# Down products of a Strassen feed-forward layer in another order, with moved sums, stores and deviation guesses

**Profiler page.** One profiled execution on the slowest core, in us unless ns is written; L12 is line 12 of the kernel. 1 busy time (PEld: TensorE's weight loads), 2 busy tenths in 40 slices (PEclk: granted clock), 3 DMA queues, 4 the chain that ended last, 5 costly groups with the idle time before them and its releaser, 6 DMA issues.

```text
span 2725.1 us, 36129 instructions; the slowest of 8 cores (2679.2 to 2725.1 us)
## 1 busy us (share of the span) xinstructions
PE 2473.9 (91%) x11585; PEld 1123.4 (41%) x11585; DVE 1518.2 (56%) x1821; ACT 772.5 (28%) x1158; POOL 654.7 (24%) x1144
## 2 busy tenths in 40 slices
PE   2786955689998999999998999999999999999998
PEld 1343422234443444444443444444444444444443
DVE  3643532456764336666665336776675336666675
ACT  1432211133531322412531222312442222401320
POOL 3781434422342001212332001122332001210210
PEclk9898977799999999999999999999999999999999
DMA  9873666568777245448768236457768336436634
GB/s 214 219 189 88 197 167 158 156 215 264 221 218 195 38 101 210 163 165 258 239 202 207 54 82 221 151 186 229 257 205 200 73 84 201 170 141 218 223 139 169
DMA packets 248647, 482.85 MB, mean 177 GB/s; under 512 B 144528, under 2 KB 157840, under 8 KB 246928
## 3 DMA queue, kind: packets, MB, share of 16 engines
q1 hardware_dynamic: 217744, 406.08, 47.1%
q0 software_dynamic: 11520, 32.51, 7.6%
q10 hardware_dynamic: 19200, 41.95, 4.7%
HBM read 411.05 MB, written 68.42 MB: 176 GB/s over the span
## 4 chain that ended last, share of the span: by engine, by line
PE 78%; DMA 10%; DVE 4%; issue 3%; POOL 2%; ACT 1%; SPq 1%; ACTq 0%; DVEq 0%; POOLq 0%
PE psP L598 21%; PE psS L598 15%; PE psP L697 11%; PE psS L697 11%; PE psP L556 8%; PE psS L521 4%; PE psP L563 4%; PE psP L532 3%; DMA wr<-scr_gu 2%; DMA acc<-w_out 2%; DMA acc<-w_dn 2%; DMA out<-acc 1%; DMA wr<-x_in 1%; DVE mx L794 1%; PE psS L532 1%
## 5 line engine op out<-in xcount | busy, mean ns | idle before, releaser
L830 DVE SCALAR_TENSOR_TENSOR tmp<-psP,tmp 128x1024 f32<-128x1024 f32 x288 | 352.8, 1225 | 444.8 <-PE psP L598 325.7
L598 PE MATMUL psS<-xs,wr 128*128 128x512 bf16 x2304 | 528.6, 379 | 5.4 <-ACT h L969 5.4
L598 PE MATMUL psP<-xn,wr 128*128 128x512 bf16 x1536 | 374.4, 388 | 109.3 <-DVE h L854 87.8
L473 POOL TENSOR_TENSOR h<-tmp,sil 128x512 bf16<-128x512 f32 x96 | 111.1, 1157 | 1298.9 <-ACT sil L1004 1298.9
L830 DVE SCALAR_TENSOR_TENSOR tmp<-psS,tmp 128x1024 f32<-128x1024 f32 x288 | 351.0, 1219 | 46.2 <-PE psS L598 44.5
L598 PE MATMUL psP<-xs,wr 128*128 128x512 bf16 x1536 | 367.5, 382 | 0.0
L598 PEld LDWEIGHTS psS<-xs,wr 128*128 128x128 bf16 x2304 | 225.2, 98 | 277.9 <-issue 6.8
L598 PEld LDWEIGHTS psP<-xn,wr 128*128 128x128 bf16 x1536 | 151.4, 99 | 299.8 <-issue 127.5
L556 PE MATMUL psP<-xn,h 128*128 128x512 bf16 x1024 | 241.5, 397 | 36.1 <-DVE acc L929 20.6
L598 PEld LDWEIGHTS psP<-xs,wr 128*128 128x128 bf16 x1536 | 151.7, 99 | 186.9 <-issue 10.5
L794 DVE TENSOR_REDUCE mx<-psS 128x1 f32<-128x128 f32 (+7 forms) x64 | 82.6, 1290 | 259.6 <-PE psS L523 259.6
(11 more groups left out here) (111 smaller groups left out, 2477.4 us busy)
## 6 DMA issues: line engine op xcount, KB each, us to landing
wr<-scr_gu SPq DMA_DIRECT2D x192, 896.0 KB, 6.7
wr<-scr_dn SPq DMA_DIRECT2D x112, 896.0 KB, 6.5
acc<-x_t ACTq DMA_DIRECT2D x32, 1024.0 KB, 19.3
out<-acc SPq DMA_DIRECT2D x32, 1024.0 KB, 10.1
xst<-x_in SPq DMA_DIRECT2D x48, 512.0 KB, 7.4
scr_gu<-xs SPq DMA_DIRECT2D x24, 640.0 KB, 4.5
h<-w_qkv POOLq DMA_DIRECT2D x12, 1024.0 KB, 15.4
scr_dn<-acc SPq DMA_DIRECT2D x8, 1120.0 KB, 6.7
```

What stands on the lines that cost most here:

```text
L473: g.tensor_tensor(hpart(0, j), t3[:, 512:1024], sil[:, 0:512], ALU.mult).then_inc(*ev("hp", s, hf, j, C11))
L598: m = t.matmul(ps[:, mat * 512:(mat + 1) * 512], wr[:, w0: w0 + 128], mov, start=(start and dc == 0), stop=(dc == 3), skip_group_check=not ...
L830: v.scalar_tensor_tensor(dst, ps, sign * DEQ, other, ALU.mult, op).then_inc(*ev("chain", s, hf, j, key))
```

**Timings so far.**

| | before |
|---|---|
| median of 3 runs (lowest to highest) | 2727.11 us (2720.01 to 3061.49) |
| the profiled execution: its own time, and span of its slowest core | 2726.67 us, 2725.1 us |
| spans of the eight cores | 2679.2 to 2725.1 us |
| mean granted TensorE clock of the cores | 0.966 to 0.973 |
| TensorE busy (PE) | 2473.9 us, 91% |
| VectorE busy (DVE) | 1518.2 us, 56% |
| ScalarE busy (ACT) | 772.5 us, 28% |
| GpSimd busy (POOL) | 654.7 us, 24% |
| chain that ended last | PE 78%, DMA 10%, DVE 4%, issue 3% |

**Reference program.**

```python
x = L0_attn_x                                  # 32 x 2048 x 1024, f32
xn = _layernorm(x, axis=-1)
# attention: q, k, v = split(xn @ w_qkv.T), 512 wide; causal softmax(q k' / sqrt(512)) v; then w_out, b_out
# feed-forward: h = silu(xn @ wg.T) * (xn @ wu.T); h @ wd.T   (hidden 3072, weights int32 / 127)
x = x + _L0_attn_ref(xn, ...) + _L0_ffn_ref(xn, ...)
```

**Change tried.** The down products go in the order 2, 6, 3, 4, 1, 7, 5 instead of 2, 6, 3, 7, 4, 1, 5. The sum for product 1 is now written over the hidden quarter 0, the sum for 4 or 7 over quarter 2, depending on the half. C21 and C22 are stored one unit earlier. The weights of values and queries of the next sequence are loaded one unit earlier in the program of GpSimd. The five input sums of half 0 of a later sequence are made one by one in its attention, after score tiles 4 to 8, instead of all at once before the additions of the last down product; those of half 1 are split over two units. The guess of the deviation stands behind the additions of three of a unit's four row blocks instead of ahead of all four. Attention takes its first bank at turn 2 instead of 0. The last two stores of the program are cut into four row blocks each, every one issued when its addition is done.

```diff
 XI = {1: 0, 3: 1, 4: 2, 6: 3, 7: 4}
-DOWN = (2, 6, 3, 7, 4, 1, 5)
+DOWN = (2, 6, 3, 4, 1, 7, 5)
+LAST = {0: 6, 1: 6, 2: 3, 3: 4}
 C11, C12, C21, C22 = 0, 1, 2, 3
...
             def store(s, hf, C):
-                q.wait_ge(*at("add", s, hf, {C11: 6, C12: 6, C21: 4, C22: 5}[C], 3))
+                q.wait_ge(*at("add", s, hf, LAST[C], 3))
                 q.dma_start(out=out_part(out, s, C, hf),
...
                             q.dma_start(out=xrow(s + 1, ti), in_=x_in[s + 1, ti * 128:(ti + 1) * 128, :]).then_inc(*ev(lx(s + 1, ti), s + 1, ti, by=16))
+                    if j == NQ + 4:
+                        store(s, hf, C21)
                     if j == NQ + 5:
-                        store(s, hf, C21)
-                    if j == NQ + 6:
                         store(s, hf, C22)
...
                         store(s, 0, C12)
-            store(NSEQ - 1, 1, C11)
-            store(NSEQ - 1, 1, C12)
+            for r in range(4):
+                q.wait_ge(*at("add", NSEQ - 1, 1, 6, r))
+                for C in (C11, C12):
+                    q.dma_start(out=out_part(out, NSEQ - 1, C, 1)[:, r, :], in_=acc_at(C, r)).then_inc(*ev(f"OS{C}", NSEQ - 1, 1, by=16))
             for C in range(4):
...
                             g.dma_start(out=h[:, 6144: 6144 + 4096], in_=w_qkv[0]).then_inc(*ev("WQ0", s + 1, by=16))
-                        if j == NQ + 5:
-                            g.wait_ge(*at("dn", s, 1, 4, 3))
+                        if j == NQ + 4:
+                            g.wait_ge(*at("dn", s, 1, 3, 3))
                             for p in (2, 1):
...
             ring = [None] * 4
-            turn = [0]
+            turn = [2]
...
                         w0 = slot * 7168 + q * 1792 + ci * 128
-                        if m_ == 2:
+                        if m_ in (1, 2):
                             mov = hpart(0, ci) if ci < 12 else av3[:, ci - 12, t1: t1 + 512]
-                            if q == 0 and ci == 11:
+                            if m_ == 2 and q == 0 and ci == 11:
                                 t.wait_ge(*at("hp", s, hf, NQ - 1, C11))
...
                             mov = hpart(1, ci) if ci < 12 else av3[:, ci - 12, t2_: t2_ + 512]
-                        elif m_ == 4:
+                        elif m_ == (7 if hf == 0 else 4):
                             mov = hpart(2, ci) if ci < 12 else av3[:, 2 + ci - 12, t1: t1 + 512]
...
                         ring[b] = ("add", s - 1, 1, mi, q)
-                    turn[0] = 0
+                    turn[0] = 2
                 attention(s)
...
-        def xsum(v, s, hf):
+        def xsum(v, s, hf, m_):
             t1, t2_ = tok(hf, 0), tok(hf, 1)
...
             b21, b22 = xn3[:, 4:8, t1: t1 + 512], xn3[:, 4:8, t2_: t2_ + 512]
-
-            def dst(m_):
-                return xs[:, XI[m_] * 2048:(XI[m_] + 1) * 2048].rearrange("p (c t) -> p c t", t=512)
-
-            v.tensor_tensor(dst(4), b21, b11, ALU.subtract).then_inc(*ev("xsum", s, hf, 4))
-            v.tensor_tensor(dst(1), b11, b22, ALU.add).then_inc(*ev("xsum", s, hf, 1))
-            v.tensor_tensor(dst(3), b12, b22, ALU.subtract).then_inc(*ev("xsum", s, hf, 3))
-            v.tensor_tensor(dst(7), b21, b22, ALU.add).then_inc(*ev("xsum", s, hf, 7))
-            v.tensor_tensor(dst(6), b11, b12, ALU.add).then_inc(*ev("xsum", s, hf, 6))
+            a, b, op = {4: (b21, b11, ALU.subtract), 1: (b11, b22, ALU.add), 3: (b12, b22, ALU.subtract),
+                        7: (b21, b22, ALU.add), 6: (b11, b12, ALU.add)}[m_]
+            dst = xs[:, XI[m_] * 2048:(XI[m_] + 1) * 2048].rearrange("p (c t) -> p c t", t=512)
+            v.tensor_tensor(dst, a, b, op).then_inc(*ev("xsum", s, hf, m_))
...
                         v.tensor_scalar_mul(nmx[:, k: k + 1], mx[:, k: k + 1], -SCALE).then_inc(*ev("nm", s, i))
+                        if s > 0 and 4 <= i < 9:
+                            if i == 4:
+                                v.wait_ge(*at("XT0", s, 6))
+                                v.wait_ge(*at("XT1", s, 7))
+                            xsum(v, s, 0, (4, 1, 3, 7, 6)[i - 4])
                     elif kind == "PT":
...
                         v.wait_ge(*at(f"GR{idx % 3}", idx))
-                    xsum(v, 0, 0)
+                    for m in (4, 1, 3, 7, 6):
+                        xsum(v, 0, 0, m)
                 for hf in range(2):
...
                     v.wait_ge(*at("hm", s, hf, NQ - 1, C21))
-                    tsum(7, 2, 3, ALU.add, s, hf, ring_h, ring_av)
+                    if hf == 0:
+                        tsum(4, 2, 0, ALU.subtract, s, hf, ring_h, ring_av)
+                    else:
+                        tsum(7, 2, 3, ALU.add, s, hf, ring_h, ring_av)
+                        v.wait_ge(*at("tsum", s, hf, 7))
+                        tsum(4, 2, 0, ALU.subtract, s, hf, h[:, 12288:18432], None)
                 elif mi == 3:
                     v.wait_ge(*at("dn", s, hf, 0, 3))
-                    v.wait_ge(*at("tsum", s, hf, 7))
-                    tsum(4, 2, 0, ALU.subtract, s, hf, h[:, 12288:18432], None)
-                elif mi == 4:
-                    v.wait_ge(*at("dn", s, hf, 3, 3))
-                    tsum(1, 0, 3, ALU.add, s, hf, ring_h, ring_av)
-                elif mi == 6:
-                    v.wait_ge(*at("dn", s, hf, 5, 3))
-                    if hf == 0:
-                        if s == 0:
-                            v.wait_ge(*at("txe", s, 15))
-                        else:
-                            v.wait_ge(*at("XT0", s, 14))
-                            v.wait_ge(*at("XT1", s, 15))
-                        xsum(v, s, 1)
-                    elif s + 1 < NSEQ:
-                        v.wait_ge(*at("XT0", s + 1, 6))
-                        v.wait_ge(*at("XT1", s + 1, 7))
-                        xsum(v, s + 1, 0)
+                    v.wait_ge(*at("tsum", s, hf, 4))
+                    tsum(1, 0, 3, ALU.add, s, hf, h[:, 0:6144], None)
+                elif mi == 4 and hf == 0:
+                    tsum(7, 2, 3, ALU.add, s, hf, h[:, 12288:18432], None)
+                elif mi == 5 and hf == 0:
+                    if s == 0:
+                        v.wait_ge(*at("txe", s, 15))
+                    else:
+                        v.wait_ge(*at("XT0", s, 14))
+                        v.wait_ge(*at("XT1", s, 15))
+                    for m in (4, 1, 3):
+                        xsum(v, s, 1, m)
+                elif mi == 6 and hf == 0:
+                    for m in (7, 6):
+                        xsum(v, s, 1, m)
                 ln = LN_UNIT.get(u) if s + 1 < NSEQ else None
-                if ln is not None:
-                    ln_guess(v, s + 1, ln)
                 for q in range(4):
...
                     for n, (C, sign) in enumerate(ADDS[m_]):
-                        if q == 0 and (m_, C) in ((2, C21), (2, C22), (3, C12), (7, C11)):
+                        if q == 0 and (m_, C) in ((2, C21), (2, C22), (3, C12), (4, C11)):
                             v.wait_ge(*at("accb", s, hf, C))
...
                     i.then_inc(*ev("add", s, hf, mi, q))
+                    if q == 2 and ln is not None:
+                        ln_guess(v, s + 1, ln)
...
         for s in range(NSEQ):
-            n = 0
+            n = 2
             for step in order(s):
```

**Predicted.** TensorE, busy 91% of the span, was taken to bound the kernel; 20.6 + 9 - 8 - 3 + 4, about 23 us, off 2727 gave 2704 us, between 2678 and 2722.

**After the run.** New time over old: 1.0077, so slower.

The changed kernel took 2752.13 us (median of 11 runs, 2737.51 to 3099.88) against 2732.44 us before (11 runs): ratio 1.0077, 95% interval 1.0051 to 1.0103. The forecast was 2704 us, 23 us less than before; it came out about 21 us more. Medians and ratios need one remark: executions in which the cores of one die show a lower clock than the other's are left out of every ratio, but not of the medians.

The account below looks back on a forecast made before the run.

Parts of the forecast that it names:

- TensorE bounds the kernel: Whole kernel: TensorE is busy 91% of the span, so only its idle stretches can be taken away.
- the 20.6 us before the first key products: Three seams between sequences: the first key product's 7.33 us wait for its bank goes, 20.6 us in all.
- the early store of C22: Behind each seam's first key product: a 3.14 us wait for a key eviction goes, about 9 us over three seams.
- 8 for the stores of C11 and C12: At the seams: values' evictions wait for these stores, giving back 2 to 3 us a seam, 8 us in all.
- 3 for the sums inside attention: In attention: the input sums moved there may cost 1 us a seam, 3 us in all.
- the stores in row blocks save 4 us at the end: Kernel end, a 9.1 us tail: only half a megabyte is left behind the last addition, guessed to save 4 us.
- the change doesn't touch the waits for weights: Gate and up products: their weight waits, 87.8 us in 8 pieces, were claimed untouched by the change.
- the largest wait, 87.8 us before the gate and up products: Gate and up products: 87.8 us in 8 pieces, taken for late weight transfers, citing a 12.15 us DMA piece.
- the strongest case on the other side: Weights' waits shrink by half as stores leave the crowded stretch earlier: 44 us more, 2660 us; over 2% faster given 6%.

**Why the prediction was wrong.**

The main cause of the slowdown is the transfers that the change moved a unit earlier, the stores of C21 and C22 and the loads of the value and query weights. They stand ahead of and beside the load of the last down weights. Its first half, which the last product needs, then lands 18.1 us after its issue instead of 10.4, the later half 24.9 instead of 12.4, and TensorE waits. With these transfers back in their old unit and all the rest of the change kept, the kernel took 0.9938 of the time before (0.9903 to 0.9973); with the whole change 1.0077 (1.0051 to 1.0103).

- That TensorE bounds the kernel and only idle stretches can be won: right. It was read too narrowly. A unit of 12.1 us also needs its 1.8 MB of weights in time, and the slack of that load was not looked at.
- That the 20.6 us before the first key products vanish, as their bank is free and the input sums are gone: the mechanism was right. With the transfers put back the last down unit and the gap behind it went from 18.6 to 12.1 us, 19.5 us over three seams. With the whole change it is 14.6 us, 12 us over three seams, in part because the last unit now starts at the lower clock after its wait.
- That the early store of C22 is worth 9 us, less 8 for the stores of C11 and C12 and 3 for the sums inside attention: this is the step that failed. It priced what waits for the moved store and not what the moved transfers are put in front of: the store of C21 now stands just ahead of the last down weights in SyncE's queue. The loads of the value and query weights, which moved as well, were in no term of the sum. The sixth down unit, at whose end TensorE waits for the last weights, grew from 12.2 to 20.5 us, 25 us over three seams, and the attention stages from 425.1 to 428.6 us. Putting the weight loads alone back gave the time from 1.0077 to 0.9977. The 9 us were too many as well: they are three times one wait of 3.14 us, that of the second key products for an eviction which waits for the store of C22. Before the change the profiled core had this wait only twice in its whole span, 5.8 us in all (the row below: total us, times, longest us), and the mean of the eight cores between sequences is 3.7 us. The charges of 8 and 3 us did not show: with the weight loads put back, and the sums still in attention, its three stages took 417.5 us, less than before.

```profile
PE psP L556 <- DVE acc L780: 5.8, 2, 3.1
```

- That the stores in row blocks save 4 us at the end: right. The last down stage went from 94.1 to 90.6 us, 3.5 us, and the time behind the last matmul from 9.2 to 5.6 us on the mean of the cores.
- That the change doesn't touch the waits for weights: wrong for the down weights, which were waited for 0.8 us at most before and 17 to 38 us after. For the largest wait, 87.8 us before the gate and up products, it was right, but for another reason than the prediction's. It took this wait for late transfers of unit weights behind the seam of two halves. Before the change 87.4 us of it lie between 366 and 520 us, in the first sequence, where the chain goes through GpSimd and its loads of raw down weights, 17 to 19 us each; the first store of results is issued at 606 us (waits of PE in 366 to 520, a piece of the chain, SyncE's queue):

```profile
PE psP L598 <- DVE h L854: 87.4, 6, 15.7
...
368.44 19.10 DMA acc<-w_out
...
606.11 1.21 SPq L302 DMA_DIRECT2D out<-acc  x1
```

- That, as the strongest case on the other side, this wait might shrink by half as stores leave a crowded stretch earlier, 44 us: it could not, as no such store had been issued by then, and with the change the wait is 90.1 us. Where the earlier stores do act they did not leave a crowded stretch, they made one.
- The first explanation after the result was wrong too: that the guess behind the additions delays the tiles and so holds SyncE's queue. The late guess alone, on the kernel before, gave 0.9976 (0.9952 to 1.0000).

By stages, on the mean of eight cores: the three sixth units +25 us, the three last ones with their gaps -12, the third to fifth units together +3, attention +3.5, the end -3.5. That is 16 us; the change measured about 21 (0.0077 of 2732). The first sequence's start was 10.3 us longer in the one profiled execution, and whether that is the change or scatter stays open. How the loss splits between stores and weight loads is open too: with the weight loads alone put back the down stages, 290.5 us with the change, still took 282.6, and with the stores put back as well 261.1, so the stores have the larger part there; but of the kernel with the stores alone put back only one run could be compared.

**What to carry to other kernels.**

Before a transfer is moved earlier, look at what stands behind it in its queue and beside it on the engines, and when that has to land. Before the change the halves of the last weights landed 11.4 and 13.8 us after their issue, and the unit that hid them lasted 12.1 us, with half a unit more for the later half: next to no slack for the first, though TensorE showed no wait over 0.8 us for them. A store that nobody waits for until later belongs behind the load that somebody waits for now.

**What the runs showed of the hardware.**

A small GpSimd operation was held for nearly the whole length of a VectorE sum between two SBUF tiles. In the changed kernel, at sequence 1 (start, length):

```profile
1434.74 0.19 POOL L424 TENSOR_TENSOR st<-st 128x1 f32<-128x1 f32 x1
1434.88 3.35 DVE L877 TENSOR_TENSOR xs<-h 128x6144 bf16<-128x6144 bf16 x1
1435.09 3.19 POOL L426 TENSOR_SCALAR st<-st 128x1 f32<-128x1 f32 x1 [0.16 <-POOL st L424]
```

An operation of the kind that takes 0.19 us just before took 3.19, until the sum ended. The Trainium skill ("SBUF — State Buffer", section "Who interferes with whom") says that a VectorE instruction with two inputs in SBUF contends with a GpSimd instruction that reads SBUF, by an exclusive lock of a port that they share; these rows agree. Such operations refine the deviation that the normalising of a tile waits for. With the guess late and the transfers put back, the last three loads of down weights were issued 3.6, 4.4 and 1.6 us later than before, and the kernel was still faster than before, at 0.9938; that the held operations are the reason for the later issue is not shown.

A wait costs more than its length: behind 7.18 us of idle time the next eleven matmuls took 4.85 us instead of 2.53, in a stretch of 12 us with a mean granted clock of 0.57, so for the most part at the lower of the two levels, 1.2 and 2.4 GHz.
